# Where the division of a finished attention head stands in VectorE's round

## The chip, the cores and the metric

The kernel runs on one core of a Trainium2 chip. The metric is the device time of one execution in microseconds (us): 3283.23 us, the median of three runs of the kernel before (3282.6 to 3285.67). Engines are named as in the profile: PE is TensorE's matmul side, PEld its weight loads, DVE is VectorE, ACT is ScalarE, POOL is GpSimd, SP is SyncE.

## The reference

A layer stack on 1024 tokens of width 512, in float32: two feed-forward blocks around a Mamba2 block, then two three-layer blocks around one attention layer. Only the attention layer concerns the change:

```python
draft = jnp.einsum('bhqd,bhkd->bhqk', qr, kr)                 # 32 heads of 16, 1024 tokens
draft = draft + jnp.where(causal_future, neg, 0)
_, draft_indices = jax.lax.top_k(draft, num_remain)           # the 128 largest of each row
mask = full(neg).at[..., draft_indices].set(0.0); mask = where(causal_future, neg, mask)
scores = jnp.einsum('bhqd,bhkd->bhqk', qr, kr) / sqrt(16) + mask
attn = jax.nn.softmax(scores, axis=-1)
out = jnp.einsum('bhqk,bhkd->bhqd', attn, v)
```

## The kernel before

The program is a sequence of stages: front, Mamba, middle, attention, back. The attention stage is written by hand for all engines in `attention_heads_fast`. The 1024 tokens are 8 tiles of 128 (t = 0 to 7), and of tile t only the (t + 1) x 128 columns that the causal mask leaves are computed. The 32 heads go through a pipeline of rounds: each engine runs a loop `for n in range(-1, 35)`, and in round n several heads are worked on at once.

- Head n + 1 gets its scores: PE computes them into `ps_z` (L1935, L1937), DVE copies them out to `z` (`evacuate`, L2215) and takes the row maxima. DVE also reads a sample of statistics from `ps_x` (L2198, L2199, L2203).
- ACT counts, in four sweeps over the tiles, how many scores of a row lie above a trial cut (`count`, L2052), and POOL moves the trial after each sweep (L2125 to L2155). After the last sweep of a head POOL writes `cut` (L2160).
- Head n - 2 gets its 128 largest picked: DVE marks what reaches the cut (`take`, L2224), PE adds the marks to a second copy of the scores in `ps_m` (`marked_scores`, L1951, L1953, L1957), and DVE finds and replaces the surplus (`pick`: L2234, MAX8 at L2237, L2239, L2243). `ps_m` is one buffer, so `marked_scores` of tile t waits for the `pick` of tile t - 1, and the `pick` of tile t waits for `marked_scores` of tile t.
- Head n - 3 gets its output: PE builds the exponents turned (`exponents`, L1986, L1988, L1991, L1994) in 12 chunks, ACT takes the exponential (`exponential`, L2063), PE multiplies with v and adds into `ps_o` (`add_v`, L2007), always two chunks behind the exponents. `ps_o` holds all tiles of one head, in one buffer.
- Head n - 4 is finished: its last two `add_v` stand at the beginning of PE's round n, and `divide` on DVE reads the sums from `ps_o` (reciprocal at L2250) and writes the output tile (L2252).

Two waits tie `divide` to PE. `divide(h)` waits until all 12 chunks of head h are in `ps_o`, and the first `add_v` of head h + 1 waits until `divide(h)` has read `ps_o`:

```python
pe.wait_ge(exp_done, g + 1)
if i == 0 and h:
    pe.wait_ge(divided, h)
```

Every engine works in the order in which its instructions are written. On PE the first `add_v` of head n - 3 stands in round n after `marked_scores(n-2, 1)`, `scores(n+1, 1)` and the exponents of chunk 2, and directly ahead of `marked_scores(n-2, 2)`.

Of the kernel before, what the change touches and what calls it, by code (L numbers as in the profile page):

```python
# [1819 lines left out]
def attention_heads_fast(nc, env, X, qT, kT, v, mixed, q_tok, k_sums):  # L1820
# [6 lines left out]
    CHUNKS = [(t, b) for t in range(NT) for b in range(0, t + 1, 4)]  # L1827
    NCH = len(CHUNKS)
    LAST_CHUNK = [max(i for i, (u, _) in enumerate(CHUNKS) if u == t) for t in range(NT)]
    CHUNKS_FIRST = (0, 1)  # L1830
    CHUNKS_AFTER_MARKED = ((), (), (), (), (), (6,), (8,), (10,))
# [10 lines left out]
    with ExitStack() as ctx:  # L1842
# [62 lines left out]
        live = lambda h: 0 <= h < AH  # L1905
# [284 lines left out]
        def _(dve):  # L2190
            def sample(h):

                dve.wait_ge(sampled, h + 1)
                if h >= 2:
                    dve.wait_ge(guessed, h - 1)
                if h:
                    dve.wait_ge(stats_done, 3 * h)
                dve.tensor_copy(stats[:, h % 2, 0], ps_sample[:, :, AD]).then_inc(stats_done, 1)  # L2198
                dve.tensor_tensor(products[:], ps_sample[:, :, 0:AD], q_tok[:, 1:NT, h, :], ALU.mult).then_inc(stats_done, 1)  # L2199

            def add_sample(h):
                dve.wait_ge(stats_done, 3 * h + 2)
                dve.tensor_reduce(stats[:, h % 2, 1], products[:], AX.X, ALU.add).then_inc(stats_done, 1)  # L2203

            def evacuate(h, t):

                dve.wait_ge(s_done, h * NT + t + 1)
                if t == 0:
                    if h >= 4:
                        dve.wait_ge(split_done, h - 3)  # L2210
                    dve.tensor_reduce(row_max[:, h % 4, 0:1], ps_z[:, 0:P], AX.X, ALU.max).then_inc(z_done, 1)
                    return
                if h >= RING:
                    dve.wait_ge(take_done, (h - RING) * W + t)
                dve.tensor_scalar(z[:, h % RING, cols(t)], ps_z[:, 0:(t + 1) * P], 0.0, NEG, ALU.add, ALU.max,  # L2215
                                  accum_out=row_max[:, h % 4, t:t + 1]).then_inc(z_done, 1)

            def take(h, t):

                if t == 1:  # L2220
                    dve.wait_ge(cut_done, h + 1)
                if h * W + t > 2:
                    dve.wait_ge(marked, h * W + t - 2)
                dve.tensor_scalar(mark[:, (h * W + t) % 2, 0:(t + 1) * P], z[:, h % RING, cols(t)], cut[:, h % 2, t - 1:t], 0.0,  # L2224
                                  ALU.is_ge, ALU.add, accum_out=taken_count[:, h, t - 1:t]).then_inc(take_done, 1)

            def pick(h, t):

                at = h * W + t - 1
                r = at % 2  # L2230
                if at >= 2:
                    dve.wait_ge(pick_done, at - 1)
                dve.wait_ge(take_done, at + 1)
                dve.tensor_scalar(surplus[:, r], ranks[:], taken_count[:, h, t - 1:t], float(TOPK), ALU.add,  # L2234
                                  ALU.is_ge).then_inc(pick_step, 1)
                dve.wait_ge(marked, at + 1)
                dve.max(top[:, r], ps_m[:, 0:(t + 1) * P]).then_inc(pick_step, 1)  # L2237
                dve.wait_ge(pick_step, 3 * at + 2)
                dve.copy_predicated(top[:, r], surplus[:, r], taken8[:]).then_inc(pick_step, 1)  # L2239
                if h >= 2:  # L2240
                    dve.wait_ge(et_done, (h - 2) * NCH + LAST_CHUNK[t] + 1)
                dve.wait_ge(pick_step, 3 * at + 3)
                dve.match_replace(picked[:, h % 2, cols(t)], top[:, r], ps_m[:, 0:(t + 1) * P], TAKEN).then_inc(pick_done, 1)  # L2243

            def divide(h):

                dve.wait_ge(av_done, (h + 1) * NCH)
                if h:
                    dve.wait_ge(divided, h)
                dve.reciprocal(inv[:], ps_o[:, :, AD]).then_inc(inv_done, 1)  # L2250
                dve.wait_ge(inv_done, h + 1)
                dve.tensor_tensor(mixed[:, :, h, :], ps_o[:, :, 0:AD], inv[:].unsqueeze(2).to_broadcast([P, NT, AD]),  # L2252
                                  ALU.mult).then_inc(divided, 1)
# [16 lines left out]
            for n in range(FIRST, LAST):  # L2270
                if live(n + 1):
                    sample(n + 1)
                    evacuate(n + 1, 0)
                    add_sample(n + 1)
                if live(n - 4):
                    divide(n - 4)
                if live(n - 2):
                    take(n - 2, 1)
                    take(n - 2, 2)
                for t in range(1, NT):  # L2280
                    if live(n - 2):
                        pick(n - 2, t)
                    if live(n + 1):
                        evacuate(n + 1, t)
                    if live(n - 2) and t + 2 < NT:
                        take(n - 2, t + 2)
            divide(AH - 1)
            dve.wait_ge(take_done, AH * W)
            by_tile = taken_count[:].rearrange("p h w -> p w h")
# [138 lines left out]
```

## Time and profile before

| | |
|---|---|
| time of the profiled execution | 3282.6 us |
| its span | 3280.7 us |
| time outside the span | 1.9 us |
| PE busy | 2958.4 us (90%) |
| DVE busy | 2472.6 us (75%) |
| ACT busy | 1991.8 us (61%) |
| POOL busy | 1653.8 us (50%) |

The busy times are over the whole program. The attention stage is the stretch from about 1960 to 3160 us. The order on the engines is fixed there, and the same two rounds repeat, so it is read by one round: who waits for whom, and whose wait ends last. A round is counted here from the start of the `take` of tile 1, the DVE instruction at L2224 that writes 128x256.

### The profile page before, as it was taken

To read this page: it belongs to the slowest core of one execution; us is meant where nothing else is said; L and a number is where in the kernel's file an instruction comes from. 1 tells how busy PE (TensorE), PEld (TensorE's weight loads), DVE (VectorE), ACT (ScalarE), POOL (GpSimd) and SP (SyncE) were. 2 spreads that over 40 slices of the span, in tenths; PEclk is the share of its full clock that TensorE was granted. 3 is DMA by queue.
4 is the path that set the end of the run, shared out by engine and by line. 5 is a ranking of instruction groups with operands and counts; after the bars stand their busy time and mean duration, and the time that the engine had idled before them with its cause. 6 is when DMAs were issued, how large, how long until landed. Compare 5 with 4: busy or idle time off the path is not lost. (4 is left out here: it accounts for less than half of the span.)

```text
span 3280.7 us, 50391 instructions
## 1 busy us (share of the span) xinstructions
PE 2958.4 (90%) x15823; PEld 1798.8 (55%) x15929; DVE 2472.6 (75%) x4628; ACT 1991.8 (61%) x4218; POOL 1653.8 (50%) x3659
## 2 busy tenths in 40 slices
PE   8999999999999999999999898378888888888779
PEld 4455455454554554544545545156666666666654
DVE  5677697696786876967968877488787878787746
ACT  2464554564645545645545334688889898989723
POOL 3245254263362442632624546677676666766503
PEclk9999999999999999999999999577778777777889
DMA  2222232232231321321322300000000000000010
GB/s 93 58 85 89 70 104 77 77 110 77 74 100 71 100 75 71 116 84 64 110 71 74 95 1 27 1 1 2 1 1 2 2 1 1 2 2 1 2 49 26
DMA packets 65803, 169.62 MB, mean 52 GB/s; under 512 B 11776, under 2 KB 19328, under 8 KB 64512
## 3 DMA queue, kind: packets, MB, share of 16 engines
q1 hardware_dynamic: 54448, 115.17, 10.8%
q10 hardware_dynamic: 11088, 51.19, 4.5%
q8 instruction: 132, 2.16, 0.3%
q14 instruction: 135, 1.11, 0.1%
HBM read 161.08 MB, written 5.24 MB: 51 GB/s over the span
## 5 line engine op out<-in xcount | busy, mean ns | idle before, releaser
L2052 ACT ACTIVATE X<-ah_z,ah_trial 128x256 bf16<-128x256 f32 (+6 forms) x896 | 731.8, 822 | 25.2 <-POOL ah_trial L2155 14.1
L1207 ACT ACTIVATE m_mix<-m_mix,m_cs 128x128 f32<-128x128 f32 x1024 | 312.9, 388 | 251.4 <-DMA m_mix<-cs_rows 251.3
L2007 PE MATMUL ah_ps_o<-a_v,X 128*128 128x17 f32 x2304 | 339.8, 275 | 0.2 <-DVE hT L2252 0.2
L2007 PEld LDWEIGHTS ah_ps_o<-a_v,X 128*128 128x128 f32 x2304 | 326.3, 213 | 0.3 <-issue 0.3
L2063 ACT ACTIVATE X<-ah_ps_e 128x512 f32<-128x512 f32 (+3 forms) x384 | 186.2, 486 | 137.6 <-PE ah_ps_e L1991 72.7
L1089 POOL TENSOR_TENSOR m_xdec<-m_xdt,m_decay_out 128x512 f32<-128x512 f32 x112 | 141.5, 1263 | 213.3 <-DVE m_xdt L1333 202.0
L1117 POOL TENSOR_TENSOR m_squares<-m_squares 128x256 f32<-128x256 f32 x128 | 105.5, 825 | 273.9 <-ACT m_squares L1219 273.9
L1013 PE MATMUL m_ps_x<-m_w_out,m_gate 128*128 128x512 f32 x512 | 233.8, 599 | 0.0
L1013 PE MATMUL m_ps_d<-m_w_out,m_gate 128*128 128x512 f32 x512 | 233.5, 599 | 0.0
L2224 DVE TENSOR_SCALAR_CACHE_REDUCE X<-ah_z,ah_cut 128x256 bf16<-128x256 f32 (+6 forms) x224 | 193.7, 875 | 51.6 <-POOL ah_cut L2160 51.6
L2215 DVE TENSOR_SCALAR_CACHE_REDUCE ah_z<-ah_ps_z 128x256 f32<-128x256 f32 (+6 forms) x224 | 183.1, 817 | 42.0 <-PE ah_ps_z L1937 40.2
L2237 DVE MAX8 ah_top<-ah_ps_m 128x8 f32<-128x256 f32 (+6 forms) x224 | 185.9, 830 | 30.1 <-PE ah_ps_m L1957 22.6
L2147 POOL TENSOR_TENSOR ah_slope<-ah_between,ah_table 128x7 f32<-128x7 f32 x128 | 193.4, 1511 | 0.0
L1953 PE MATMUL ah_ps_m<-a_kT,a_qT 128*128 128x512 bf16 (+3 forms) x290 | 112.7, 423 | 80.0 <-DVE tables L2243 80.0
L1340 DVE TENSOR_TENSOR m_mix<-m_mix,m_cb 128x1024 f32<-128x1024 f32 x128 | 171.4, 1339 | 17.8 <-ACT m_mix L1210 17.5
L2243 DVE MATCH_REPLACE8 tables<-ah_top,ah_ps_m 128x256 bf16<-128x256 f32 (+6 forms) x224 | 182.5, 815 | 0.0
L2052 ACT ACTIVATION_READ_ACCUMULATOR X<-ah_z,ah_trial 128x1 f32 x896 | 175.3, 196 | 0.0
L1180 ACT ACTIVATE m_xbc<-m_xbc 128x1024 f32<-128x1024 f32 x80 | 84.6, 1058 | 147.5 <-DVE m_xbc L1316 147.4
L1074 POOL TENSOR_TENSOR m_xdt<-m_w_proj 128x256 f32<-128x256 f32 x32 | 24.9, 777 | 285.0 <-PE m_ps_d L887 283.6
L1316 DVE SCALAR_TENSOR_TENSOR m_xbc<-m_b_tok,m_conv_p,m_xbc 128x1023 f32<-128x1023 f32 (+2 forms) x96 | 129.5, 1349 | 44.6 <-ACT m_xbc L1172 42.4
L2125 POOL TENSOR_TENSOR ah_trial<-ah_signs,ah_table 128x7 f32<-128x7 f32 x128 | 26.1, 204 | 263.4 <-ACT X L2052 260.8
L887 PE MATMUL m_ps_y<-hT,m_w_proj 128*128 128x512 f32 x320 | 153.4, 602 | 5.3 <-ACT m_gate L1152 3.3
(319 smaller groups left out, 7774.6 us busy)
## 6 DMA issues: line engine op xcount, KB each, us to landing
m_mix<-cs_rows SPq DMA_DIRECT2D x128, 512.0 KB, 4.3
m_w_proj<-in_w_proj ACTq DMA_DIRECT2D x69, 512.0 KB, 3.2
m_fade<-fade_rows SPq DMA_DIRECT2D x224, 128.0 KB, 2.9
m_w_out<-in_w_out ACTq DMA_DIRECT2D x7, 2048.0 KB, 7.9
X<-in_x SPq DMA_DIRECT2D x8, 256.0 KB, 5.4
m_w_out<-in_w_out SPq DMA_DIRECT2D x1, 2048.0 KB, 9.9
x_away<-X SPq DMA_DIRECT2D x1, 2048.0 KB, 7.3
X<-x_away SPq DMA_DIRECT2D x8, 256.0 KB, 6.1
```

The source lines that it names most:

```text
L887: last = pe.matmul(out, weights[:, k, :], tokens[:, k, :], start=start and k == 0, stop=stop and k == KH - 1, skip_group_check=True)
L1013: last = pe.matmul(ps_out[c % 2], gate[:, half * 4 + i, c * P:(c + 1) * P], w_out[:, half * 4 + i, :], start=(half == 0 and i == 0), stop= ...
L1207: act.activation(mix[:, u % 3, h, :], mix[:, u % 3, h, :], ACT.Relu, bias=cs[:, c, h0 + h:h0 + h + 1], scale=-1.0).then_inc(lag_done, 1)
L1340: dve.tensor_tensor(mix[:, u % 3], mix[:, u % 3], cb[:, c, :].unsqueeze(1).to_broadcast([P, HU, P]), ALU.mult).then_inc(mix_done, 1)
L2007: last = pe.matmul(ps_o[:, t, :], eT[:, g % 3, b * P:(b + 1) * P], v[:, b0 + b, h // REP, :], start=i == 0 and b == 0, stop=b0 + b == t, s ...
L2052: act.activation(sign[:, at % 2, 0:(t + 1) * P], z[:, h % RING, cols(t)], ACT.Sign, bias=trial[:, h % RING, 0, t - 1:t], scale=-1.0, accum ...
L2063: act.activation(eT[:, g % 3, 0:w * P], ps_e[g % 2][:, 0:w, :].rearrange("p b q -> p (b q)"), ACT.Exp, scale=0.25).then_inc(exp_done, 1)
L2147: pool.tensor_tensor(slope[:, 0], between[:, 1], table[:, 5], ALU.pow).then_inc(own, 1)
L2215: dve.tensor_scalar(z[:, h % RING, cols(t)], ps_z[:, 0:(t + 1) * P], 0.0, NEG, ALU.add, ALU.max, accum_out=row_max[:, h % 4, t:t + 1]).the ...
L2224: dve.tensor_scalar(mark[:, (h * W + t) % 2, 0:(t + 1) * P], z[:, h % RING, cols(t)], cut[:, h % 2, t - 1:t], 0.0, ALU.is_ge, ALU.add, acc ...
L2237: dve.max(top[:, r], ps_m[:, 0:(t + 1) * P]).then_inc(pick_step, 1)
L2243: dve.match_replace(picked[:, h % 2, cols(t)], top[:, r], ps_m[:, 0:(t + 1) * P], TAKEN).then_inc(pick_done, 1)
```

## The change

The change takes the call of `divide` from its place ahead of the first two `take` and puts it behind the first turn of the tile loop, that is behind `pick`, `evacuate` of tile 1 and `take` of tile 3.

```diff
                     sample(n + 1)
                     evacuate(n + 1, 0)
                     add_sample(n + 1)
-                if live(n - 4):
-                    divide(n - 4)
                 if live(n - 2):
                     take(n - 2, 1)
                     take(n - 2, 2)
...
                         evacuate(n + 1, t)
                     if live(n - 2) and t + 2 < NT:
                         take(n - 2, t + 2)
+                    if t == 1 and live(n - 4):
+                        divide(n - 4)
             divide(AH - 1)
```

On DVE, at the beginning of a round of the attention stage (the first round that has a division):

```order
 L2211 TENSOR_REDUCE ah_row_max<-ah_ps_z 128x1
 L2203 TENSOR_REDUCE ah_stats<-ah_products 128x7
-L2250 RECIPROCAL ah_inv<-ah_ps_o 128x8
-L2252 TENSOR_TENSOR hT<-ah_ps_o,ah_inv 128x8x16
 L2224 TENSOR_SCALAR X,ah_taken_count<-ah_z,ah_cut 128x256
 L2224 TENSOR_SCALAR X,ah_taken_count<-ah_z,ah_cut 128x384
...
 L2215 TENSOR_SCALAR ah_z,ah_row_max<-ah_ps_z 128x256
 L2224 TENSOR_SCALAR X,ah_taken_count<-ah_z,ah_cut 128x512
+L2250 RECIPROCAL ah_inv<-ah_ps_o 128x8
+L2252 TENSOR_TENSOR hT<-ah_ps_o,ah_inv 128x8x16
 L2234 TENSOR_SCALAR ah_surplus<-ah_ranks,ah_taken_count 128x8
 L2237 MAX ah_top<-ah_ps_m 128x8
```

The two instructions of the division moved down past the two `take` (256 and 384 columns), the `pick` of tile 1, the `evacuate` of tile 1 and the `take` of tile 3 (512 columns); they stand now right ahead of the `pick` of tile 2.

On PE, in the same part of a round, the order is one and the same in both kernels (L1991 and L1994 end the exponents of chunk 2, L2007 is the first `add_v` of a head, L1951 to L1957 are `marked_scores` of tile 2, L1935 begins `scores` of tile 2):

```order
L1991 MATMUL ah_ps_e<-a_qT,a_kT 128x128 x3
L1994 MATMUL ah_ps_e<-ident_bf,future_bf 128x128
L2007 MATMUL ah_ps_o<-a_v,X 128x17
L1951 MATMUL ah_ps_m<-future_bf,ident_bf 128x128
L1953 MATMUL ah_ps_m<-a_kT,a_qT 128x384
L1957 MATMUL ah_ps_m<-X,ah_ident_taken 128x384
L1935 MATMUL ah_ps_z<-future_bf,ident_bf 128x128
```

Nothing moved on PE: the `add_v` that waits for the division still stands between the exponents of chunk 2 and `marked_scores` of tile 2.

## Rows read from the trace of the kernel before

**Rows 1.** Windows: attention stage, two rounds, a round's first part and its end

```profile
core 0: us, PE busy (x) PEld busy (x) DVE busy (x) ACT busy (x) POOL busy (x), PEclk, DMA share, GB/s
1960.00:3160.00 1200.00, 959.01 (x7778) 747.08 (x7870) 923.63 (x2369) 974.15 (x2312) 774.05 (x2647) 0.79 0.01 3
2703.66:2735.32 31.66, 26.21 (x224) 21.18 (x227) 26.22 (x69) 28.72 (x71) 22.06 (x80) 0.82 0.01 1
2735.32:2768.50 33.18, 27.85 (x224) 22.26 (x227) 26.33 (x69) 28.93 (x71) 22.07 (x80) 0.76 0.01 2
2703.66:2715.66 12.00, 9.79 (x77) 7.70 (x78) 11.24 (x37) 10.98 (x28) 9.96 (x38) 0.78 0.01 2
2720.71:2730.20 9.49, 8.50 (x83) 6.70 (x83) 9.10 (x17) 9.49 (x23) 4.50 (x16) 1.00 0.01 2
```

**Rows 2.** Waits from 2190 to 3130 us: us in total, times, longest us

```profile
PE ah_ps_m L1951 <- DVE X L2224: 63.7, 29, 3.2
ACT X L2063 <- PE ah_ps_e L1991: 62.0, 71, 2.4
DVE ah_inv L2250 <- PE ah_ps_o L2007: 59.1, 29, 3.4
DVE X L2224 <- POOL ah_cut L2160: 31.4, 29, 2.1
```

**Rows 3.** Timeline of DVE, a round's beginning: start, us, instruction [idle before]

```profile
2701.90 0.21 DVE L2250 RECIPROCAL ah_inv<-ah_ps_o 128x8 f32<-128x8 f32 x1 [1.68 <-PE ah_ps_o L2007]
2702.14 0.29 DVE L2252 TENSOR_TENSOR hT<-ah_ps_o,ah_inv 128x128 f32<-128x128 f32 x1
2703.66 0.48 DVE L2224 TENSOR_SCALAR_CACHE_REDUCE X<-ah_z,ah_cut 128x256 bf16<-128x256 f32 x1 [1.22 <-POOL ah_cut L2160]
2704.06 0.08 DVE L2224 DVE_READ_ACCUMULATOR X<-ah_z,ah_cut 128x1 f32 x1
...
2706.44 0.74 DVE L2224 TENSOR_SCALAR_CACHE_REDUCE X<-ah_z,ah_cut 128x512 bf16<-128x512 f32 x1
...
2707.11 0.23 DVE L2234 TENSOR_SCALAR ah_surplus<-ah_ranks,ah_taken_count 128x8 int32<-128x8 f32 x1
2707.43 0.57 DVE L2237 MAX8 ah_top<-ah_ps_m 128x8 f32<-128x384 f32 x1
```

**Rows 4.** Timeline of POOL, the cut of this round and the start towards the next

```profile
2703.41 0.21 POOL L2160 TENSOR_TENSOR ah_cut<-ah_trial,ah_slope 128x7 f32<-128x7 f32 x1
...
2730.40 0.20 POOL L2125 TENSOR_TENSOR ah_trial<-ah_signs,ah_table 128x7 f32<-128x7 f32 x1 [2.12 <-ACT X L2052]
```

**Rows 5.** Timeline of PE in the same round

```profile
2704.20 0.29 PE L1951 MATMUL ah_ps_m<-future_bf,ident_bf 128*128 128x128 bf16 x1 [2.34 <-DVE X L2224]
...
2705.99 0.31 PE L1994 MATMUL ah_ps_e<-ident_bf,future_bf 128*128 128x128 bf16 x1
2706.09 0.56 PE L2007 MATMUL ah_ps_o<-a_v,X 128*128 128x17 f32 x2
2706.49 0.27 PE L1951 MATMUL ah_ps_m<-future_bf,ident_bf 128*128 128x128 bf16 x1
...
2706.87 0.52 PE L1957 MATMUL ah_ps_m<-X,ah_ident_taken 128*128 128x384 bf16 x1
...
2715.88 0.59 PE L1953 MATMUL ah_ps_m<-a_kT,a_qT 128*128 128x512 bf16 x1 [1.46 <-DVE tables L2243]
...
2726.39 0.38 PE L1988 MATMUL ah_ps_e<-ah_rows,ah_minus_rows 128*128 128x512 bf16 x1
```

**Rows 6.** Timeline of ACT in the same round, its waits and its end

```profile
2718.75 0.60 ACT L2063 ACTIVATE X<-ah_ps_e 128x512 f32<-128x512 f32 x1 [1.47 <-PE ah_ps_e L1991]
...
2720.71 0.38 ACT L2063 ACTIVATE X<-ah_ps_e 128x256 f32<-128x256 f32 x1 [0.45 <-PE ah_ps_e L1994]
...
2730.06 0.19 ACT L2052 ACTIVATION_READ_ACCUMULATOR X<-ah_z,ah_trial 128x1 f32 x1
```

**Rows 7.** Timeline of DVE, the first `take` of the following round

```profile
2735.32 0.48 DVE L2224 TENSOR_SCALAR_CACHE_REDUCE X<-ah_z,ah_cut 128x256 bf16<-128x256 f32 x1 [0.80 <-POOL ah_cut L2160]
```

## The prediction

> **What bounds the kernel now.** I read the windows first. In the attention stage no engine is full: of 1200 us PE is busy 959, ACT 974, DVE 924 [rows 1]. Two rounds alternate, 31.66 and 33.18 us long from one first `take` to the next [rows 1]. With every engine at about 80%, the time is set by a chain that goes over several engines, so I looked next at who waits for whom, and then followed one round through the timelines.
>
> The table of waits shows two on DVE that touch the change [rows 2]: the division waits for PE's last `add_v` (59.1 us in 29 rounds, 2.0 each), and the first `take` waits for POOL's cut (31.4 us in 29, 1.1 each). They follow one another in every round, and the question is which one ends last. The timeline of one round answers it [rows 3]. The division waits until 2701.90 and is done at 2702.43 (2702.14 + 0.29). Then DVE stands idle again for 1.22 us, because the cut is finished only at 2703.62 (2703.41 + 0.21) [rows 4], and `take` starts at 2703.66. All 29 rounds have this second wait [rows 2], so in none does the division hold up `take`; it is work done inside a wait that exists anyway.
>
> From 2703.66 the chain runs like this. DVE works through `take`, `pick` and `evacuate` almost without a hole until the `pick` of tile 5 at about 2715.66: 11.24 us busy of 12.00 [rows 1]. At 2715.88 PE, which had waited 1.46 us for that `pick`, starts on tile 6 [rows 5]. Its exponents release ACT at 2718.75 and 2720.71, after waits of 1.47 and 0.45 us [rows 6]. From there ACT has no hole up to 2730.20: 9.49 us busy of 9.49 [rows 1], and its last count ends at 2730.25 [rows 6]. That releases POOL at 2730.40 [rows 4], and POOL's cut releases the next first `take` at 2735.32 [rows 7]. So a delay that DVE gets between the first `take` and the `pick` of tile 5 is handed on by each link, since each link was waiting for the one before.
>
> **The change, part by part.**
>
> *Taken from the front of the round: nothing gained.* The two instructions take 0.53 us (2701.90 to 2702.43) and the wait ahead of them 1.68 [rows 3], but the cut ends last. Without the division the wait for the cut is longer and ends at the same moment. Gain 0, with the cut as the cover; only if POOL were 1.19 us earlier (2702.43 to 2703.62) would the division show there.
>
> *Put behind `take` of tile 3: 0.53 us of DVE work in the gapless part.* In the same round that `take` ends, and the next DVE instruction starts, at 2707.11 [rows 3]. The division will find its `add_v` long done (it was done before 2701.90), so it does not wait, and ends at 2707.11 + 0.53 = 2707.64.
>
> *The new wait, on PE.* The first `add_v` of the next head may not start before the division has read `ps_o`. It started at 2706.09, right after the exponents of chunk 2 [rows 5]. PE sees a DVE result some 0.06 us after its end (`take` ends at 2704.06 + 0.08 = 2704.14, PE starts at 2704.20 [rows 3, 5]). So `add_v` starts at 2707.64 + 0.06 = 2707.70 instead of 2706.09: 1.61 us later. What is queued behind it on PE is `marked_scores` of tile 2, then the scores of tile 2, the turned rows and the exponents of chunk 3. Who waits for the first of these is DVE: MAX8 of tile 2 started at 2707.43, which is 0.04 us after PE's last matmul for it (2706.87 + 0.52 = 2707.39) [rows 3, 5]. From the start of `add_v` to MAX8 it is 2707.43 - 2706.09 = 1.34 us. So MAX8 moves to 2707.70 + 1.34 = 2709.04, 1.61 us later. The 0.53 us of the division is inside these 1.61; the other 1.08 is DVE standing idle. The two engines, which worked beside each other here, now take turns: DVE to 2707.64, PE to about 2709.00, DVE again.
>
> The bounds of this step: no less than 0.53 us (DVE does that much more in the gapless part, if PE had been free to go on), no more than 1.61 plus what the clock does below. I take 1.61, since the order on PE leaves no way around.
>
> The Trainium skill, "TensorE: Matmul & The Clock Gate", section "Step-by-step: what each phase is for", says that PE's queue can pull weight loads ahead of running matmuls, but that the matmuls stay in program order. By a reordering queue `marked_scores` would pass the waiting `add_v` and the step would cost its lower bound; by the page's rule it costs the whole turn. Whether a wait is passed no row of the kernel before shows, as it waits there for something else each time; I follow the order of the program.
>
> *Is it given back later in the round?* PE and DVE are shifted by the same 1.61 us from `marked_scores` of tile 2 on, so their further play is the same, and DVE has next to no hole until 2715.66 to catch up in. ACT's exponentials at 2718.75 and 2720.71 come 1.61 later; what ACT does before that ends earlier and its waits grow. Given back: 0. If ACT had been the one that others wait for here it would absorb part, but it is the one that waits.
>
> *The clock.* The granted clock was 0.82 in the first of the two rounds and 0.76 in the second [rows 1]. As it is either full or half (2.4 or 1.2 GHz), that is 0.18 x 2 x 31.66 = 11.4 us and 0.24 x 2 x 33.18 = 15.9 us at half. The second round is 1.52 us longer: 0.34 us for each of the 4.5 us more at half. In the part of a round where the new wait falls PE is at half clock already: the 384 columns at 2706.87 took 0.52 us, where 512 took 0.38 in the stretch from 2720.71 to 2730.20, whose granted clock is 1.00 [rows 1, 5]. The wait adds 1.61 us of idle PE to each round. If time at half clock grows by as much, that is 0.34 x 1.61 = 0.55 us. Bounds from the two rounds: if all rounds became like the better one, -1.52 / 2 = -0.76 us per round; if each gets once more the difference between them, +1.52. I take +0.5, between 0 and the second bound and nearest to the row on idle time. This is an estimate, the weakest term.
>
> *How many rounds.* The first division is in round 4, and `take` needs head n - 2, so the last round where it matters is n = 33: 30 rounds. In round 34 nothing stands between the old and the new place. The last three have no scores ahead of them, but the same order on PE, and their first `take` waits for the cut too. I count them the same.
>
> *Sum.* 30 x (1.61 + 0.5) = 63.3 us. Against the profiled execution: span 3280.7 + 63.3 = 3344.0, plus 1.9 outside the span = 3345.9. That execution took 3282.6, the median of the runs is 3283.23, 0.6 higher, which I leave aside. I say 3345.
>
> **Rivals.**
> 1. *The clock falls much further* (slower still). A stall of 1.61 us in the middle of a stretch that is half-clocked already prolongs it into tiles 3 and 4, and PE, which is now just behind DVE there, becomes the link that is waited for. Price: the upper bound, (1.61 + 1.52) x 30 = 94 us: 3377. For it: half clock follows the idle stretch of 2.34 us at the round's beginning [rows 5]. Against: PE still waits for DVE further on, 1.46 us ahead of tile 6 [rows 5], which is slack for a slower PE. The Trainium skill, "TensorE: Matmul & The Clock Gate", section "HAM oscillation — how this bites in real kernels", tells of waits that come back in each turn of a loop and set the clock back each time, which is this rival; the half clock in every round agrees.
> 2. *The clock gets better, or the step costs only part.* The rounds settle on another rhythm, with fewer stretches at half: (1.61 - 0.76) x 30 = 25.5 us: 3308. With the matmuls passing the waiting `add_v`, 0.53 x 30 = 16 us: 3299. Against: nothing in the change shortens a wait of PE.
> 3. *Hidden.* The delay is absorbed further on: 3283. It needs ACT to be late on its own account, but ACT waited 1.47 and 0.45 us at the two exponentials [rows 6].
> 4. *Faster.* PE stays at full clock through the round: 0.34 x (11.4 + 15.9) / 2 = 4.6 us saved per round against 1.61 lost, -3.0 x 30 = -91 us: 3192. It decides from 1.61 / 0.34 = 4.7 us less at half clock per round on. Against: the change adds idle time on PE and removes none.
>
> **How the numbers follow.** Forecast 0.72, its own range 3322 to 3362 (30 rounds by 1.3 to 2.65). Rival 1: 0.14. Rival 2: 0.09. Rival 3: 0.02. Rival 4: 0.03. A measurement of this kernel tells about 0.2% (6.6 us) from no change. Faster 0.03, within that bound 0.02, slower 0.95, as rivals 1 and 2 are slower too. The range 3315 to 3378 takes in rival 1 to its price and the upper part of rival 2.
>
> **What would show it.** In the profile of the changed kernel: the wait of the division for PE is gone, and the first `take` waits for the cut for 3.4 us per round (1.68 + 0.53 + 1.22) instead of 1.1. PE's `add_v` has a new wait for the division, about 1.5 us in each of 30 rounds, and MAX8 of tile 2 a new wait of about 1.1 us. From the first `take` to that MAX8 5.38 us instead of 3.77 (2707.43 - 2703.66), with the first `take` still 0.04 us behind the cut. ACT's waits before the exponentials are longer. If two rounds together are longer by less than 3.2 us, the clock has given some back, by more, it has taken. I am wrong if `marked_scores` of tile 2 starts before the division ends, or if the first `take` starts sooner after ACT's last count than now.

## The result and the profile after

The changed kernel takes 3335.18 us (median of four runs, 3334.58 to 3335.61) against 3283.72 (four runs, 3282.6 to 3285.67): ratio 1.0156, 95% interval 1.0138 to 1.0174. It is 51.5 us slower; the prediction said 3345 in a range from 3315 to 3378. The profiled execution has a span of 3334.0 us, 53.3 more than before.

The windows of two rounds (from one first `take` to the next) and of the stage show where to look. The columns are those of [rows 1]: stretch, its length, busy time of PE, PEld, DVE, ACT and POOL, granted clock, DMA share, GB/s.

```profile
2732.15:2765.64 33.49, 26.49 (x224) 21.29 (x227) 26.12 (x69) 28.72 (x71) 22.00 (x80) 0.81 0.01 1
2765.64:2800.21 34.57, 28.53 (x224) 22.93 (x227) 26.28 (x69) 28.74 (x71) 22.01 (x80) 0.75 0.01 2
2190.00:3030.00 840.00, 683.24 (x5510) 549.74 (x5584) 646.12 (x1699) 703.95 (x1718) 539.76 (x1939) 0.77 0.01 1
```

DVE and ACT are as busy per round as before (26.1 to 26.3 and 28.7 us), the rounds are longer: 33.49 and 34.57 us against 31.66 and 33.18. On these two engines all of the loss is waiting. The table of waits of the changed kernel, from 2190 to 3180 us (us in total, times, longest), says which:

```profile
ACT X L2063 <- PE ah_ps_e L1994: 120.7, 85, 5.4
DVE X L2224 <- POOL ah_cut L2160: 106.5, 29, 6.5
DVE ah_top L2237 <- PE ah_ps_m L1957: 58.8, 69, 1.4
PE ah_ps_o L2007 <- DVE hT L2252: 43.0, 29, 1.6
```

The wait of the division for PE (59.1 us) is gone in this stretch, but the first `take` waits 106.5 us for the cut instead of 31.4 [rows 2]: the one wait has become the other. New is the wait of PE's `add_v` for the division, 43.0 us in 29 rounds, 1.48 each. ACT waits more before its exponentials: 120.7 us against 55.4 for this pair, while its waits for L1991 fell only from 62.0 [rows 2] to 53.2.

The timeline of DVE in one round, to be compared with [rows 3]:

```profile
2765.64 0.48 DVE L2224 TENSOR_SCALAR_CACHE_REDUCE X<-ah_z,ah_cut 128x256 bf16<-128x256 f32 x1 [3.44 <-POOL ah_cut L2160]
...
2769.09 0.20 DVE L2250 RECIPROCAL ah_inv<-ah_ps_o 128x8 f32<-128x8 f32 x1
2769.33 0.29 DVE L2252 TENSOR_TENSOR hT<-ah_ps_o,ah_inv 128x128 f32<-128x128 f32 x1
2769.54 0.22 DVE L2234 TENSOR_SCALAR ah_surplus<-ah_ranks,ah_taken_count 128x8 int32<-128x8 f32 x1
2771.13 0.57 DVE L2237 MAX8 ah_top<-ah_ps_m 128x8 f32<-128x384 f32 x1 [1.37 <-PE ah_ps_m L1957]
```

and of PE in the same round, to be compared with [rows 5]:

```profile
2767.97 0.31 PE L1994 MATMUL ah_ps_e<-ident_bf,future_bf 128*128 128x128 bf16 x1
2769.77 0.58 PE L2007 MATMUL ah_ps_o<-a_v,X 128*128 128x17 f32 x2 [1.48 <-DVE hT L2252]
2770.19 0.27 PE L1951 MATMUL ah_ps_m<-future_bf,ident_bf 128*128 128x128 bf16 x1
2770.25 0.52 PE L1953 MATMUL ah_ps_m<-a_kT,a_qT 128*128 128x384 bf16 x1
2770.57 0.52 PE L1957 MATMUL ah_ps_m<-X,ah_ident_taken 128*128 128x384 bf16 x1
```

The two engines take turns. PE has ended the exponents of chunk 2 and stands for 1.48 us while DVE comes to the division; DVE ends it and stands for 1.37 us while PE catches up. From the first `take` to MAX8 of tile 2 it is 2771.13 - 2765.64 = 5.49 us, before 3.77.

To see what the rest of a round does, I cut each of the 27 rounds with all heads at work (4 to 30) into four parts, by the starts and ends in DVE's timeline. Means in us, in brackets the time at half clock (that in the second row is for the second and third part together, most of it in the second):

| | before | changed |
|---|---|---|
| first `take` to MAX8 of tile 2 | 3.78 (3.78) | 5.49 (5.49) |
| to MAX8 of tile 3 | 2.87 (1.50) | 3.30 (2.57) |
| to the end of `pick` on 640 columns | 5.42 | 5.40 |
| to the next first `take` | 20.33 (8.27) | 19.96 (7.63) |
| round | 32.40 | 34.15 |

1.71 us are the turn-taking; 30 x 1.71 = 51.3, nearly the whole of the 51.5. Behind it the second part takes 0.43 more, with more time at half clock, and the last part 0.37 less, with less. In the trace the 27 rounds account for 47.4 us of the 53.3, the three rounds behind them for another 4.4. Whether the near equality is a law or a coincidence is what the experiments were for.

A correction to names: the `pick` that ends at 2715.66 is that on 640 columns, so it is of tile 4, and PE starts on tile 5 at 2715.88; the prediction calls them tile 5 and 6. No number hangs on it.

### The profile page after: what moved, and what is told of

It is laid out like the page before. It is cut to its first block and busy times, and to the rows that moved or that the text cites. A ratio compares the mean times of both kernels' runs of the same rounds, so it can differ in the third digit from the quotient of the medians.

```text
span 3334.0 us, 50391 instructions
## 1 busy us (share of the span) xinstructions
PE 2975.7 (89%) x15823; PEld 1814.0 (54%) x15929; DVE 2472.3 (74%) x4628; ACT 1987.7 (60%) x4218; POOL 1653.5 (50%) x3659
## 5 line engine op out<-in xcount | busy, mean ns | idle before, releaser
L2007 PE MATMUL ah_ps_o<-a_v,X 128*128 128x17 f32 x2304 | 353.9, 282 | 44.6 <-DVE hT L2252 44.6
L2007 PEld LDWEIGHTS ah_ps_o<-a_v,X 128*128 128x128 f32 x2304 | 338.6, 220 | 51.9 <-ACT X L2063 49.8
```

The costliest lines, as they stand in the source:

```text
L2007: last = pe.matmul(ps_o[:, t, :], eT[:, g % 3, b * P:(b + 1) * P], v[:, b0 + b, h // REP, :], start=i == 0 and b == 0, stop=b0 + b == t, s ...
```

## Experiments

Each time stands beside the kernel before on the same chip. Theory A is the prediction's: turn-taking, paid one to one. B and C are rivals about the division itself: by B it is the late release of `ps_o`, by C the 0.53 us of work on DVE and the clock. D and F came up on the way: by D any place behind the cut is as good as the front, by F the clock's stretches hold the rounds in a pattern (a rhythm) that swallows small delays.

**1. Is it the order on PE? The first `add_v` behind `marked_scores` and `scores` of tile 2.** The change, and:

```diff
-                    if h * NCH + i >= 2:
+                    if h * NCH + i >= 2 and i != 2:
                         add_v(h * NCH + i - 2)
...
+                    if live(n - 3) and t == 2:
+                        add_v((n - 3) * NCH)
```

> The changed kernel (division behind take of tile 3), and on PE the first add_v of a head is moved behind marked_scores and scores of tile 2, so that nothing DVE needs at once is queued behind its wait. Theory A (the cost is the turn-taking: marked_scores stands behind the waiting add_v): MAX8 of tile 2 is then held up by DVE's own work alone, first take to MAX8 about 4.2 us instead of 5.49 in the changed kernel and 3.78 before, so about 0.45 us per round over the kernel before, 30 x 0.45 = 13: 3297 (3288 to 3309 with the clock). Theory B (the late release of ps_o itself delays ACT and the chain, wherever add_v stands): stays at about 3335. Theory C (the 0.53 us of DVE work was all, the rest was the clock): about the same as the changed kernel too, since DVE does the same work at the same place.

Measured 3296.94 (3281.34 to 3299.01) against 3286.0, ratio 1.0024 (1.0002 to 1.0047). The division is at the place of the change, yet of the change's 51.5 us only 10.9 are left, so B and C fall. The timeline of PE:

```profile
2704.23 0.31 PE L1994 MATMUL ah_ps_e<-ident_bf,future_bf 128*128 128x128 bf16 x1
2704.57 0.26 PE L1951 MATMUL ah_ps_m<-future_bf,ident_bf 128*128 128x128 bf16 x1
```

`marked_scores` of tile 2 now follows the exponents without a wait for the division. First take to MAX8 is 4.04 us. But the 11 us that remain are not 0.26 x 30: rounds 4 to 30 are 32.36 us on the mean, as long as before (32.40). The loss of the traced execution stands in the last three rounds, 31 to 33: they take 5.3, 4.0 and 5.2 us more than before (the last one counted to the end of the last division). The first of them, here and then in the kernel before:

```profile
3056.91:3092.59 35.68, 33.12 (x196) 26.31 (x196) 20.23 (x51) 25.69 (x61) 18.79 (x69) 0.55 0.00 0
3059.60:3090.03 30.43, 24.39 (x198) 20.15 (x200) 20.25 (x52) 25.54 (x62) 18.85 (x69) 0.78 0.00 1
```

The granted clock is 0.55 against 0.78. Theory A named the right time for a wrong reason: a delay of 0.26 us per round cost nothing where it arose.

**2. Three other places for the division**, with everything else as before.

```diff
                     take(n - 2, 1)
                     take(n - 2, 2)
+                if live(n - 4):            # e2: here
+                    divide(n - 4)
...
                         pick(n - 2, t)
+                    if t == 1 and live(n - 4):   # e6: here
+                        divide(n - 4)
...
                         evacuate(n + 1, t)
+                    if t == 1 and live(n - 4):   # e3: here
+                        divide(n - 4)
                     if live(n - 2) and t + 2 < NT:
                         take(n - 2, t + 2)
```

> The division stands right behind take of tiles 1 and 2, ahead of pick of tile 1. Theory A: add_v is not held up (the division ends 1.46 us after the first take, add_v is due at 2.43), DVE has 0.53 us more in the gapless part, of which some 0.1 to 0.2 is hidden in the short waits ahead of MAX8: +0.35 us per round, 30 x 0.35 = 10: 3294 (3285 to 3304). Theory B (any division out of the front costs what the change costs): 3335. Theory D (a place behind the cut is as good as the front): 3284.

> The division stands behind evacuate of tile 1 and ahead of take of tile 3, 0.67 us earlier than in the change. Theory A: the division ends 3.31 us after the first take, PE sees it 0.15 later, add_v starts at 3.46 instead of 2.43, MAX8 of tile 2 follows 1.34 later at 4.80: +1.02 us per round, 30 x 1.02 = 31: 3314 (3305 to 3325). If the cost is the DVE work alone (theory C), the place makes no difference to the change: its DVE part gives 16 us, or all of the change, 3335.

> The division stands behind pick of tile 1 and ahead of evacuate of tile 1, between the place that cost nothing (behind take 2: MAX8 of tile 2 0.12 later) and the one that cost all (ahead of take 3: 1.05 later). The division ends 2.97 us after the first take, PE starts add_v 0.15 later at 3.12, MAX8 of tile 2 at 4.46: 0.68 us later than before. Theory A: 30 x 0.68 = 20: 3304. Theory F: one of the two rhythms, so 3284 to 3290 or 3335 to 3338, by whether 0.68 is beyond the edge.

Measured: e2 3286.63 against 3286.0, ratio 1.0004 (0.9989 to 1.0018). e6 3324.11 (3314.15 to 3335.15) against 3285.8, 1.0105 (1.0074 to 1.0135). e3 3337.99 against 3286.0, 1.0160 (1.0146 to 1.0175). The local delay of MAX8 of tile 2 came out as worked out in two of them: 0.71 (e6, expected 0.68) and 1.05 (e3, 1.02). In e2 it is 0.14 where 0.35 was expected, and its time is that of the kernel before, as D says for this place. The totals of the other two did not follow A either. e3 has 0.66 us less turn-taking than the change and costs the same, 52 us where A said 31. Its timeline on DVE shows where the rest goes:

```profile
2738.11 0.20 DVE L2250 RECIPROCAL ah_inv<-ah_ps_o 128x8 f32<-128x8 f32 x1
2738.35 0.29 DVE L2252 TENSOR_TENSOR hT<-ah_ps_o,ah_inv 128x128 f32<-128x128 f32 x1
2738.56 0.73 DVE L2224 TENSOR_SCALAR_CACHE_REDUCE X<-ah_z,ah_cut 128x512 bf16<-128x512 f32 x1
2740.15 0.57 DVE L2237 MAX8 ah_top<-ah_ps_m 128x8 f32<-128x384 f32 x1 [0.71 <-PE ah_ps_m L1957]
...
2744.07 0.70 DVE L2237 MAX8 ah_top<-ah_ps_m 128x8 f32<-128x512 f32 x1 [1.00 <-PE ah_ps_m L1957]
```

and on PE:

```profile
2742.96 0.27 PE L1951 MATMUL ah_ps_m<-future_bf,ident_bf 128*128 128x128 bf16 x1
2743.03 0.63 PE L1953 MATMUL ah_ps_m<-a_kT,a_qT 128*128 128x512 bf16 x1
```

There is a second wait, 1.00 us at MAX8 of tile 3. The 512 columns take PE 0.63 us there, where they took 0.38 at full clock [rows 5]: the half clock lasts on into tile 3, and PE, always just behind DVE, becomes late. From MAX8 of tile 2 to MAX8 of tile 3 it is 3.91 us on the mean (2.87 before), with 3.69 of it at half. Of the 27 rounds of e3, 25 are then between 34.0 and 34.2 us long, one like the other, where the kernel before alternates between 31.67 and 33.18.

The trace of e6 is of the execution of 3335.15 us, and two losses add up in it. Here are rounds 4 to 30 and the stretch from the last first `take` to the end of the last division, first in e6 and then in the kernel before:

```profile
2184.23:3086.48 902.25, 747.84 (x6039) 601.34 (x6120) 707.78 (x1859) 777.69 (x1891) 595.08 (x2134) 0.78 0.01 1
3146.26:3209.49 63.23, 59.43 (x352) 51.17 (x354) 21.26 (x56) 12.09 (x24) 0.80 (x4) 0.53 0.00 1
2184.92:3059.60 874.68, 728.34 (x6039) 585.08 (x6120) 708.50 (x1860) 778.22 (x1891) 595.97 (x2134) 0.79 0.01 1
3117.83:3157.80 39.97, 36.47 (x352) 31.71 (x354) 20.74 (x54) 11.98 (x24) 0.80 (x4) 0.90 0.01 1
```

The 27 rounds are 27.6 us longer, 1.02 each for a delay of 0.71. Another 23.3 us are lost behind the last first `take`, where the granted clock is 0.53 instead of 0.90 for the same 352 matmuls. Of its four executions two took 3333 and 3335 us and two 3314 and 3315; that the shorter two were spared this loss at the end would explain the step of 20 us, but they have no trace.

**3. DVE work without any wait on PE.** The division at the front as before, and extra work behind `take` of tile 3, or at the front.

```diff
                         take(n - 2, t + 2)
+                    if t == 1 and live(n - 4):
+                        filler(n - 4)           # e5: three reciprocals, as in e4 behind divide
...
+                    if t == 1 and live(n - 4) and live(n - 2):
+                        dve.tensor_reduce(spent[:, n - 4:n - 3], z[:, (n - 2) % RING, cols(3)], AX.X, ALU.max)   # e9
```

> The kernel before with three more small reciprocals (about 0.2 us each, written to a tile that nobody reads) behind the division at the front of each round from the first division on. Theory A (the front is covered by the wait for the cut, 1.22 and 0.80 us are left): no change, 3284, and the wait for the cut shorter by 0.6. If work at the front were paid for: 31 x 0.6 = 19, 3302.

> The kernel before, with the division at the front, and three more small reciprocals (some 0.6 us together, written to a tile that nobody reads) behind take of tile 3. No wait on PE is touched. Theory A (each delay between first take and pick of tile 5 is paid one to one): MAX8 of tile 2 some 0.5 us later per round, 30 x 0.5 = 15: 3299. Theory F (the clock's stretches hold the rounds in a rhythm: small delays are swallowed by it, larger ones throw the rounds into the next rhythm, 34.13 us a round as in the run with the division ahead of take 3): either 3284 to 3290, or 3335.

> As e5, with a dose that counts: one reduction over 512 columns of z (about 0.6 us, its result is read by nobody) on DVE behind take of tile 3, the division at the front as before. Nothing on PE waits for it. First take to MAX8 of tile 2 about 4.3 us, 0.5 more than before. Theory A (paid one to one): 29 x 0.5 = 15: 3300. Theory F (rhythm): no change, 3284 to 3290, as with 0.26 more in the run with add_v behind; or, if 0.5 is beyond the edge, 3315 to 3335 as with 0.71 more in the run with the division behind pick of tile 1.

Measured: e4 3284.45 against 3286.0, 0.9997 (0.9983 to 1.0011); e5 3284.85 against 3285.8, 0.9998 (0.9988 to 1.0007). Both doses were too small: the three reciprocals took 0.29 us together, not 0.6, and in e5 MAX8 of tile 2 is not later at all (3.78), so e5 tells nothing. In e4 the division is followed by the extra work and the wait for the cut shrinks:

```profile
2699.64 0.29 DVE L2258 RECIPROCAL ah_spent<-ah_taken 128x3 f32<-128x3 f32 x3
2700.93 0.48 DVE L2225 TENSOR_SCALAR_CACHE_REDUCE X<-ah_z,ah_cut 128x256 bf16<-128x256 f32 x1 [1.00 <-POOL ah_cut L2161]
```

1.00 instead of 1.22 us, with first takes as far apart as before: the cut is the cover, as the prediction said, tried at about a third of the dose planned. e9 has a dose that counts, MAX8 0.41 later (4.19), and took 3281.0 (3276.35 to 3287.72) against 3283.81, ratio 0.9995 (0.9985 to 1.0004). Paid one to one it would have been 12 us slower. In its trace, which is of the fastest of its ten executions, the rounds are even shorter than before, 32.14 us on the mean, and the clock stood at half for 11.0 us of a round and not 13.6. So A as a law (each delay is paid) falls as well.

**4. Idle matmuls in PE's waits.** They compute nothing that is used; the results go to a buffer that is free then. e7 and e8 put them ahead of `marked_scores` of tile 1 in the kernel before, and ahead of the waiting `add_v` in the changed one:

```diff
+                    pe.wait_ge(pick_done, (n - 2) * W)       # e7, ahead of the tile loop
+                    for _ in range(4):
+                        pe.matmul(ps_m[:, BANK:2 * BANK], env.ident_bf[:], kT[:, 0, 0:BANK], start=True, stop=True, ...)
...
+                    if i == 2 and h:                         # e8, ahead of the first add_v; out is the other ps_e
+                        pe.wait_ge(exp_done, h * NCH + 2)
+                        for _ in range(3):
+                            pe.matmul(out, env.ident_bf[:], kT[:, 0, 0:BANK], start=True, stop=True, ...)
```

> The kernel before with four idle matmuls of 512 columns (into a half of ps_m that nobody reads then) on PE, in its wait of 2.3 and 1.9 us ahead of marked_scores of tile 1. They take 1.7 us at half clock and 0.9 at full and fit in the wait. Theory F, and the term on the clock in the prediction (half clock follows idle PE): less time at half clock, above all between first take and MAX8 of tile 2 and in the longer one of the two rounds; 0.34 us gained for each us at half that vanishes: with 3 to 8 of the 13.6 us per round gone, 30 to 80 us: 3200 to 3255. If the clock does not follow PE's idle time here: 3284.

> The changed kernel with three idle matmuls of 512 columns on PE between the exponents of chunk 2 and the add_v that waits for the division: they take 1.3 us at half clock, as long as the new wait. The turn-taking stays (first take to MAX8 of tile 2 5.49 us). Theory A alone (the change's 51 us are 30 x 1.71 of turn-taking, the clock gives and takes the same): 3335. If part of it is the clock after the new idle time: the part from MAX8 of tile 2 to MAX8 of tile 3 falls from 3.30 back to 2.87, and the sum by 0.4 us a round or more: 3310 to 3323.

e7: 3284.88 against 3285.8, ratio 0.9997 (0.9988 to 1.0007): no gain, an expectation missed. 13.05 us of a round were at half instead of 13.6: 0.7 less up to MAX8 of tile 2 and 0.3 less in the next two parts, but 0.5 more in the last. In the kernel before PE had stopped at 2701.86 [rows 5], and the half clock of this place begins at 2702.20:

```profile
2701.86:2702.20 0.34, 0.00 (x0) 0.00 (x0) 0.27 (x2) 0.34 (x3) 0.34 (x1) 1.00 0.00 0
2702.20:2704.20 2.00, 0.00 (x1) 0.01 (x1) 0.78 (x4) 2.00 (x5) 1.62 (x7) 0.50 0.01 4
```

A filling inside the wait may simply be late for it. e11, which also fills ahead of the wait, has only 0.3 us at half between first `take` and MAX8. e8: 3306.82 against 3285.8, 1.0067 (1.0050 to 1.0084), lower than both expectations. First take to MAX8 of tile 2 is 5.12 us on the mean, not the 5.49 expected. With the stall filled, the change costs 21 us and not 51. MAX8 of tile 2 to MAX8 of tile 3 is 2.84 us as expected, and only 10.4 us of a round are at half (15.7 in the changed kernel).

**5. Filling the wait ahead of tile 5**, where the kernel before falls to half clock for the long last part of a round; e11 fills the front as well:

```diff
+                    if t == 5 and live(n - 2) and live(n - 3):      # e10, ahead of marked_scores
+                        g = (n - 3) * NCH + 6
+                        pe.wait_ge(exp_done, g - 1)
+                        idle(ps_e[g % 2][:].rearrange("p b q -> p (b q)"), 5)
...
+                    if i == 1 and live(h + 1):                      # e11 too, ahead of the finished head's last add_v
+                        pe.wait_ge(pick_done, (h + 1) * W)
+                        idle(ps_m[:, BANK:2 * BANK], 3)
...
+                if live(n - 2) and live(n - 3):                     # and ahead of the tile loop
+                    idle(ps_m[:, BANK:2 * BANK], 3)
```

> The kernel before with five idle matmuls of 512 columns (into the free ps_e buffer) on PE ahead of marked_scores of tile 5, where PE waits 1.46 us for DVE. At full clock they take 1.1 us and fit. Half clock begins in the kernel before right at the end of this wait. Theory F with the clock as its cause: the half clock behind it goes, the part of a round from pick of tile 4 to the next first take falls from 20.3 us on the mean towards 18.6 (which it took in the rounds of other runs that had no half clock there): up to 1.7 a round, 3235 to 3265. If the clock does not follow this idle time: 3284.

> As e10, and also idle matmuls at the front of a round: three ahead of the last add_v of the finished head (its division has 1.2 and 0.8 us to spare) and three in the wait ahead of marked_scores of tile 1. If both stretches at half clock follow idle PE, the granted clock of the attention stage rises above 0.9 and the time falls below that of e10, by 0.3 us a round or more between first take and MAX8 of tile 2 (3.38 at full clock against 3.78): 3225 to 3255. If the front cannot be kept at full clock: as e10 or up to 10 us slower.

e10: 3237.02 against 3283.81, ratio 0.9853 (0.9837 to 0.9870). e11: 3228.74, ratio 0.9829 (0.9812 to 0.9845): faster than both kernels, by 55 us than the one before. The timeline of PE in e10 shows the filling (L2014) and what follows at full clock, 0.38 us for 512 columns where the kernel before has 0.59 [rows 5]:

```profile
2686.95 1.24 PE L2014 MATMUL ah_ps_e<-a_kT,ident_bf 128*128 128x512 bf16 x5
2688.56 0.38 PE L1953 MATMUL ah_ps_m<-a_kT,a_qT 128*128 128x512 bf16 x1 [0.36 <-DVE tables L2252]
```

The windows of the stage for e10 (first) and e11:

```profile
2190.00:3030.00 840.00, 694.07 (x6251) 550.78 (x6335) 713.25 (x1879) 788.73 (x1915) 600.71 (x2147) 0.89 0.01 2
```

```profile
2190.00:3030.00 840.00, 697.50 (x6451) 544.13 (x6557) 712.34 (x1885) 789.83 (x1930) 602.40 (x2163) 0.97 0.01 2
```

A granted clock of 0.89 and 0.97 instead of 0.79. The last part of a round in e10 takes 18.64 us on the mean instead of 20.33, every round nearly the same (18.58 to 18.99), with 1.5 us at half instead of 8.3.

**6. The change with the clock held up.** e11 with the division at the place of the change, and five idle matmuls in the new stall:

```diff
+                    if i == 2 and h:
+                        pe.wait_ge(exp_done, h * NCH + 2)
+                        idle(ps_e[(h * NCH + 3) % 2][:].rearrange("p b q -> p (b q)"), 5)
...
-                if live(n - 4):
-                    divide(n - 4)
...
+                    if t == 1 and live(n - 4):
+                        divide(n - 4)
```

> The division at the place of the change, in the kernel whose waits on PE are filled (e11, 3229), and the new wait of PE filled too, with five idle matmuls. The clock is then full nearly everywhere, and what is left is the turn-taking by itself. Theory A: DVE ends take of tile 3 some 3.15 us after the first take, the division 0.53 later, PE sees it at 3.83, MAX8 of tile 2 follows add_v by about 0.9 us at full clock (1.34 at half): 4.7 instead of 3.38, 1.3 a round, 30 x 1.3 = 39: 3268 (3262 to 3278), and nothing changes behind MAX8 of tile 2. Theory F alone (the change costs by the clock, the stall itself is swallowed): 3229 to 3240.

Measured 3262.4 (3260.07 to 3267.84), ratio to the kernel before 0.9929 (0.9913 to 0.9946), so 34 us more than e11. The window of the stage, with the clock, and the timeline of DVE:

```profile
2190.00:3030.00 840.00, 687.15 (x6344) 522.27 (x6448) 689.57 (x1841) 762.64 (x1859) 584.83 (x2095) 0.99 0.01 2
```

```profile
2726.08 0.48 DVE L2241 TENSOR_SCALAR_CACHE_REDUCE X<-ah_z,ah_cut 128x256 bf16<-128x256 f32 x1 [3.44 <-POOL ah_cut L2177]
...
2729.56 0.29 DVE L2269 TENSOR_TENSOR hT<-ah_ps_o,ah_inv 128x128 f32<-128x128 f32 x1
...
2730.79 0.57 DVE L2254 MAX8 ah_top<-ah_ps_m 128x8 f32<-128x384 f32 x1 [0.76 <-PE ah_ps_m L1957]
```

First take to MAX8 of tile 2 is 4.71 us, as worked out beforehand, against 3.38 in e11: 1.33 us of pure turn-taking at full clock. Most rounds are 31.53 us long, against 30.23 for the undisturbed ones of e11: 1.30 more, with all other parts equal to within 0.05 (MAX8 of tile 2 to tile 3 2.83 and 2.82, the next part 5.38 and 5.43, the last 18.62 and 18.60). With hardly any half clock in play this delay is indeed paid one to one; it is the only one that was tried there. The 39 us expected are 34 measured, as e11 still has rounds with half clock and e12 hardly any: the mean rounds are 30.51 and 31.62, so e11 loses 0.28 us a round to the clock and e12 0.09, which is 6 us in 30 rounds.

## Why the prediction came out as it did

- **Nothing gained at the front: right.** The first `take` waits for the cut for 3.44 us (3.43 were worked out). e4 agrees.
- **PE's `add_v` waits, and `marked_scores` behind it: right in kind.** 1.61 us were predicted, 1.71 measured; PE's new wait is 1.48 us (about 1.5 predicted), that of MAX8 1.37 (about 1.1). The 0.1 is nearly all in how soon PE sees the division's end: 2769.33 + 0.29 = 2769.62 to 2769.77 is 0.15 us, not the 0.06 read from a `take`. e1 shows that it is the order on PE, not the late division, that costs: 41 of 51 us go with one `add_v` moved. The Trainium skill's rule that matmuls stay in program order ("TensorE: Matmul & The Clock Gate", "Step-by-step: what each phase is for") is borne out: nothing passed the waiting `add_v`.
- **Not given back later: right for the order, not as a law.** At full clock it holds to 0.03 us (e12). At the clock that the kernel before has it does not, in rounds 4 to 30: 0.41 and 0.26 us per round cost nothing (e9, e1), 0.71 cost 1.02 (e6), 1.05 cost as much as 1.71 (e3 and the change).
- **The clock term: the step that failed.** +0.5 us a round was put in; measured are +0.43 behind the stall and -0.37 in the last part, together about 0. The time at half did grow, from 13.6 to 15.7 us a round, but 1.71 of these 2.1 us are the longer first part itself, which was at half throughout already. The failure is that of the form: I priced the clock as so many us at half for so many us of idle PE, to be added to the stall. It is not a sum. A stall can throw a round from one pattern of full and half stretches into another, and in e3 and e9 the pattern decides more than the stall. Rival 1 and rival 2 were the two sides of this, and both are seen: e3 loses 0.7 us a round more than its stall, the filled e8 loses 0.59 for 1.34. Rival 1 was also argued from a misread row: in the round shown the clock does not fall behind the idle stretch of 2.34 us but 0.34 us after it begins.
- **The total.** The sum was 63.3 us, measured are 51.5. The excess of 11.8 is the clock term of 15, less the 3 by which the turn-taking was too small (30 x 0.1). That the turn-taking alone makes 51.3 is right for this kernel but, by e3, partly luck.

## What to carry to other kernels

Before a wait is moved, read what stands in the program behind both of its ends: here the consumer's release stood in front of the matmul that DVE needs next, so a division of 0.53 us cost 1.7. A wait that is only the first of two in a row is free where it is; removing it only lengthens the second. Where PE sits just behind another engine and its clock is at half for much of the time, look at what precedes each fall of the clock before shaving work: filling one wait with idle matmuls gave 47 us here, while no place tried for the division was clearly faster than the front.

## What the runs showed of the hardware

- The granted clock fell to half although PE was never idle for long. The kernel before has a wait of 1.46 us ahead of tile 5 [rows 5], and the window behind it reads a clock of 0.65 (below); five idle matmuls in that wait (1.24 us) held it at full, 3284 to 3237 us. Four idle matmuls at the beginning of a round, after the fall, gained nothing (e7).
- Rounds fall into patterns. Before: 31.67 and 33.18 in turn; e3: 34.1 each; the change: 34.6, mostly with a 33.4 or 33.5 after one to three of them; e6 between them, from 32.5 to 34.2. Delays up to about 0.4 us a round are swallowed, those of 0.71 and 1.05 cost more than themselves (1.02 and 1.74), that of 1.71 costs 1.75. Where the edge lies between 0.41 and 0.71, and whether it lies elsewhere for a delay on DVE than for one on PE, was not settled.
- Why one execution of e1 came in at 3281 and the others at 3296 to 3299 stays open; its granted clock was 0.923 against 0.910 to 0.913. The trace is of one that took 3296, and its loss at the end of the stage, like that of e6, has no cause shown.
- A kernel with two buffers for `ps_o`, which would free PE from the division, has no run here, so what it would give is open.

```profile
2715.88:2720.71 4.83, 4.76 (x33) 3.72 (x35) 4.30 (x10) 2.92 (x8) 2.87 (x9) 0.65 0.00 0
```

(Windows of the kernel before, the stretch behind PE's wait of 1.46 us.)
